# A wait on TensorE between the second and the third chunk of the first group's projections, in a fused three-layer attention kernel

**Profile.** One profiled execution on the slowest core, in us unless ns is written; L12 is line 12 of the kernel. 1 busy time (PEld: TensorE's weight loads), 2 busy tenths in 40 slices (PEclk: granted clock), 3 DMA queues, 4 the chain that ended last, 5 costly groups with the idle time before them and its releaser, 6 DMA issues.

```text
span 249.0 us, 8784 instructions; the slowest of 8 cores (248.1 to 249.0 us)
## 1 busy us (share of the span) xinstructions
PE 239.6 (96%) x3820; PEld 222.0 (89%) x3820; DVE 175.3 (70%) x366; ACT 156.1 (63%) x273; POOL 87.2 (35%) x94
## 2 busy tenths in 40 slices
PE   7899999999999999999999999998999999999991
PEld 7888999999998999999999999997999998998881
DVE  2877597477668837856794982669489476878985
ACT  3667976787577666757656784836916915824381
POOL 2048727628423540642133240225132411231342
PEclk9988888888888888888888888888999999999999
DMA  7599051043023000000000000000000000000002
GB/s 125 96 278 244 13 140 33 4 127 89 3 66 109 3 3 0 3 3 4 1 3 3 3 3 3 0 3 3 3 3 4 0 3 0 4 3 21 3 3 65
DMA packets 5768, 9.16 MB, mean 37 GB/s; under 512 B 1473, under 2 KB 3521, under 8 KB 5730
## 3 DMA queue, kind: packets, MB, share of 16 engines
q1 hardware_dynamic: 5730, 8.60, 13.5%
HBM read 8.07 MB, written 0.52 MB: 35 GB/s over the span
## 4 chain that ended last, share of the span: by engine, by line
PE 88%; DVE 8%; issue 1%; ACT 1%; POOL 1%; POOLq 0%; DVEq 0%; ACTq 0%
PE ps_ring L254 15%; PE ps_ring L255 14%; PE ps_ring L256 14%; PE ps_ring L697 10%; PE ps_o L660 7%; PE ps_ring L629 7%; PE ps_s L603 7%; PE ps_ring L563 3%; PE ps_s L618 3%; PE ps_o L515 2%; PE ps_ring L539 2%; PE ps_o L680 2%; PE ps_ring L532 1%; DVE prob L1098 1%; DVE smax L1091 1%
## 5 line engine op out<-in xcount | busy, mean ns | idle before, releaser
L1223 POOL TENSOR_TENSOR prob<-prob,ssum 128x1024 f32<-128x1024 f32 (+1 forms) x24 | 38.9, 1620 | 86.9 <-DVE ssum L1105 86.9
L811 ACT ACTIVATE qk<-ps_ring 128x512 f32<-128x512 f32 (+1 forms) x66 | 39.2, 595 | 20.9 <-PE ps_ring L256 20.8
L811 ACT ACTIVATE vt<-ps_ring 128x512 f32<-128x512 f32 x48 | 27.9, 597 | 6.0 <-PE ps_ring L256 5.7
L1091 DVE TENSOR_REDUCE smax<-ps_s 128x16 f32<-128x1024 f32 (+1 forms) x24 | 25.0, 1041 | 8.9 <-PE ps_s L603 7.1
L1103 DVE TENSOR_REDUCE ssum<-prob 128x16 f32<-128x1024 f32 (+1 forms) x24 | 24.7, 1031 | 4.8 <-ACT prob L841 4.7
L841 ACT ACTIVATE prob<-prob 128x1024 f32<-128x1024 f32 (+1 forms) x24 | 21.9, 914 | 9.6 <-DVE prob L1098 9.5
L1098 DVE TENSOR_TENSOR prob<-ps_s,smax 128x1024 f32<-128x1024 f32 (+1 forms) x24 | 25.1, 1044 | 0.7
L629 PE MATMUL ps_ring<-ident,prob 128*128 128x128 f32 x160 | 24.0, 296 | 0.0
L1001 DVE TENSOR_TENSOR ot_lo<-ps_o,ot_hi 128x512 fp32r<-128x512 f32 x32 | 20.4, 680 | 4.4 <-ACT ot_hi L811 4.3
L660 PEld LDWEIGHTS ps_o<-pt,vt 64*64 64x64 f32 x1024 | 18.4, 149 | 4.7 <-issue 3.6
L811 ACT ACTIVATE ot_hi<-ps_o 128x512 fp32r<-128x512 f32 x32 | 17.3, 593 | 8.1 <-PE ps_o L660 7.7
(11 more groups left out here) (147 smaller groups left out, 673.3 us busy)
## 6 DMA issues: line engine op xcount, KB each, us to landing
wo_raw<-in_wo SPq DMA_DIRECT2D x2, 512.0 KB, 6.3
raw_a<-in_wqk SPq DMA_DIRECT2D x3, 256.0 KB, 6.5
raw_a<-in_wv SPq DMA_DIRECT2D x1, 512.0 KB, 6.4
raw_b<-in_wq SPq DMA_DIRECT2D x1, 512.0 KB, 7.0
raw_a<-in_wq SPq DMA_DIRECT2D x1, 512.0 KB, 3.3
raw_b<-in_w_geglu SPq DMA_DIRECT2D x1, 512.0 KB, 3.4
raw_b<-in_wo SPq DMA_DIRECT2D x1, 512.0 KB, 6.9
kt<-in_ctx SPq DMA_DIRECT2D x1, 384.0 KB, 5.8
```

The lines of the kernel that those rows point to most:

```text
L811: return act.activation(dst, src, ACT.Copy)
L1091: dve.tensor_reduce(top, ps, AX_X, ALU.max).then_inc(max_done, 1)
L1223: pool.tensor_tensor(p, p, ssum[:, u % 2, 0:a.heads].unsqueeze(2).to_broadcast([P, a.heads, SEQ]), ALU.mult).then_inc(prob_ready, 1)
```

**Starting point.**

| what | us |
|---|---|
| measured time, median of 3 (lowest, highest) | 250.56 (250.47, 250.88) |
| time of the profiled execution | 250.75 |
| its span, slowest core (all: 248.1 to 249.0) | 249.0 |
| TensorE busy | 239.6 (96%) |
| VectorE busy | 175.3 (70%) |
| ScalarE busy | 156.1 (63%) |
| GpSimd busy | 87.2 (35%) |

**Computes.**

```python
def cross_attention(x, ctx, wq, wk, wv, wo, bo):          # 16 heads of 64
    q, k, v = x @ wq.T, ctx @ wk.T, ctx @ wv.T            # split into heads
    attn = softmax(einsum('bihd,bjhd->bhij', q, k) * 64 ** -0.5)
    return einsum('bhij,bjhd->bihd', attn, v) @ wo.T + bo

# layer 0: x (128, 64, 128), ctx (128, 64, 96)
x = cross_attention(layer_norm(x, ln1), layer_norm(x, ln1), ...1) + x   # self attention
x = cross_attention(layer_norm(x, ln2), ctx, ...2) + x                  # cross attention
x = geglu_ffn(layer_norm(x, ln3), ...) + x                              # 128 -> 2 x 512 -> 128
# layer 1: 8 heads of 128, with a mask over the keys
out = softmax_attention(x @ Wq, ctx @ Wk, ctx @ Wv, mask) @ Wo + x
return layer_norm(out, gamma, beta)
```

**Change tried.** Ahead of the third chunk (k = 2) of the first group's queries and keys, TensorE waits until the second chunk (k = 1) has been copied out of its PSUM bank. The bank that the third chunk writes is another one, and was free already. Nothing else is changed: the same matmuls, copies and transfers, in the same order on each engine.

```diff
                 if v == SELF.first and k % 2 == 0:
                     pe.wait_ge(self_low, k // 2 + 1)
+                if v == SELF.first and k == 2:
+
+                    ring_read(pe, [("query", v, 1)])
                 if v == CROSS.first and k == 0:
```

**Predicted.** TensorE, busy 96% of the span, was taken as the bound; a pause costing 1.70 to 1.94 us gave 250.56 + 1.8 = 252.4 us as likeliest. Expected was 252.3 us, between 250.6 and 253.3 us.

**After the run.** The edit saved 6.0% of the run time.

The changed kernel takes 235.48 us (235.40 to 235.76, five executions) against 250.63 us: a ratio of 0.940, 95% interval 0.939 to 0.941. It is 6% faster, where 0.7% slower was forecast. The profiled execution took 235.48 us, with a span of 233.7 us on its slowest core, core 5, and 232.4 to 233.7 us on all.

What follows compares the result with a forecast made beforehand.

Steps and rivals of the forecast that it cites:

- TensorE taken as the bound of the time: From the third chunk on, TensorE, busy 96% of the span, was said to recover early lost time hardly anywhere.
- The pause costs what it delays: Ahead of the third chunk, TensorE stands still 11.26 + 0.05 - 9.61 = 1.70 us, and everything behind moves by as much.
- The clock's fall comes at the same moment or moves with the work: Near 13.2 us: if the clock falls at the same moment, the loss is 1.94 us; if it moves back, 1.70 us.
- The rival on the other side: Pause delays the clock's fall by 20 us or more, 0.12 us back per microsecond: 249.8 us; faster overall given 0.15.
- The clock stays low through many short waits later on: Argument against the clock's fall being put off: later short waits leave the clock low; no size given.
- The fall to 1.2 GHz in the pause: Slow side: TensorE could drop to 1.2 GHz in the pause ahead of the third chunk, adding some 1.5 us.

Runs made afterwards that it cites:

- the first four runs: Real-operand fill in the changed kernel's pause, 251.88 us; wait two chunks later, 235.94; wait in second group, 251.57; kernel before without its identity matmuls, 251.63.

**Why the prediction was wrong.**

**What gained the time.** The main cause is TensorE's granted clock. Before, it fell from 1.00 to 0.81 of the full 2.4 GHz near 13 us and stayed there until about 173 us; after, it stays at 1.00 through all of that. The self and the cross attention, which are TensorE's queue almost without a break, shrink from 156.7 to 140.2 us between their first and last scores, and the kernel from 250.63 to 235.48 us. With the pause in place but filled by nine matmuls on real operands (weights and activations), the third chunk started just as late, the clock fell again and the kernel took 251.88 us; with four matmuls on the identity in the same place it took 235.65 us. The two kernels have the same waits and the same order of everything else and differ only in the fill (1.21 us and 1.05 us long), so the 16.2 us between them are due to what TensorE works on in that one microsecond. (They ran on two chips, on which the kernel before took 250.75 and 250.62 us.)

**TensorE taken as the bound of the time: right.** It was 96% busy before, and the shorter matmuls went almost wholly into the time; after, it still holds 73% of the chain of work that ended last, against 88%.

**The pause costs what it delays: right, but the term was too large.** The idle time ahead of the third chunk was forecast at 1.70 us, to be lost one for one; after, it was 0.96 us, and the third chunk started 1.13 us later than an unbroken sequence would have had it (10.68 - 8.04 - 1.51 us, the first two chunks' time before), and the first scores 1.0 us later (15.80 against 14.77 us). The end of VectorE's copy, 11.26 us, was read off core 0, on which the three weight splits ahead of it had to wait 0.60 us for ScalarE and ran from 8.64 to 10.66 us. On core 3 of the same execution they ran from 8.10 to 10.00 us and the copy ended at 10.60 us, though its first chunk began at the same time (8.11 against 8.10 us); after, on core 5, the splits ran from 8.03 to 9.92 us and the copy ended at 10.53 us. One core was taken for all eight. Where the gain is taken away, the price shows bare: 251.88 - 250.75 = 1.1 us with the real matmuls in the pause.

**The clock's fall comes at the same moment or moves with the work: this step failed.** The prediction took the fall as a fact of the kernel that a pause could shift by a microsecond or two, and priced the loss at 1.70 or 1.94 us by it. The fall doesn't move, it is missing. A break of 0.35 us is enough for that: with the third chunk waiting only for the weight splits, and not for the copy behind them, the kernel took 235.00 us.

**The rival on the other side was named, with the right quantity, and mis-sized.** It said that a pause might put the fall off by 20 us and give 249.8 us; that it might keep the fall away altogether was not said. The rate that it used, 0.12 us for each microsecond, was nearly right: 16.5 us over the 156.7 us of the self and the cross attention is 0.105. It is less than 0.12 because at the full clock TensorE has to wait more: of 141.8 us in that stretch it is idle for 2.8 us (14.2 to 156.0 us), against 0.6 of 158.3 us before (13.2 to 171.5 us); with these 2.2 us added, 18.7 of 158.3 us is 0.118. What was wrong was to stop at 20 us, where the slow stretch had some 160.

**"The clock stays low through many short waits later on": a misreading, and no argument.** This was set against the rival. There were not many waits: from 14.8 to 171.5 us TensorE of core 0 stood idle once, for 0.33 us at 169.4 us. The next idle time is this one, and the clock came back right behind it:

```profile
172.57 0.42 PE L254 MATMUL ps_ring<-fxt_hi,w_self_lo 128*128 128x256 f32 x1 [0.81 <-DVE fxt_lo L945]
```

```profile
172.75:173.00 0.25, 0.25 (x3) 0.81 0.00 0
173.00:173.25 0.25, 0.25 (x4) 0.89 0.00 0
173.25:173.50 0.25, 0.25 (x5) 1.00 0.00 0
```

(Length, TensorE's busy us, granted clock, DMA share, GB/s.) With the wait put into the second group instead, a pause of 0.78 us at 18 us, after the fall, left the clock at 0.81, and that kernel took 251.57 us; its clock came back near 175.7 us, some 2.4 us behind an idle time of 0.81 us at the same place of the program. So a pause of about 0.8 us did not bring the clock back in one place and stands just ahead of its return in another, and neither says whether a pause keeps it from falling.

**The fall to 1.2 GHz in the pause: did not come.** Behind the pause the first three matmuls took 0.43 us and the next three 0.34 us, which is the full clock's spacing (0.35 us). The fall did come on four cores when the matmuls on the identity ahead of the first chunk were left out, which gave TensorE 1.64 us of idle time there: on core 1 three matmuls then took 0.64 us.

What stays open is which quantity the chip weighs and over what; the runs only compare pauses, places and operands. Being busy is not enough to bring the clock down: after, TensorE of core 5 had no idle time at all from 24.3 to 75.2 us, in a mix of chunks, scores, transposes and values, and its clock stayed at 1.00. What makes the first dense stretch, eight chunks back to back, different from that one was not tried. How a shorter break than 0.35 us would do wasn't tried, nor a pause on one core of a pair alone.

**What to carry to other kernels.**

If the granted clock of an all-core kernel falls early and stays down, look at TensorE's first long dense stretch, and try a short break in it before tuning anything behind it: here 0.35 us of idle time bought 15.6 us, and nothing of the later program had to change. Put the break ahead of the fall: behind it, a pause of 0.78 us gave nothing. In a forecast, don't carry the clock of the old trace over to a kernel that changes what TensorE does shortly ahead of the fall; give "the fall doesn't come" a chance and a price of its own, from the length of the slow stretch.

**What the runs showed of the hardware that was not expected.**

- The clock falls by pairs of neighbouring cores. In every execution with its cores on record, cores 0 and 1, 2 and 3, 4 and 5, 6 and 7 were both up or both down, also when the other pair of their die was not: with the real fill, cores 2 and 3 ran at 0.997 and 1.000 and took 233.1 and 233.0 us, cores 0 and 1 at 0.874 and took 249.8 and 249.5 us. Since the slowest core counts, one fallen pair costs as much as four.
- A pair stayed up in 6 of 64 cases in the kernel before (16 executions of four pairs; 1 of 32 in the eight beside the first four runs, 5 of 28 in the seven on the other chip), in 2 of 20 with the real fill and in 1 of 20 with the pause after the fall; against 20 of 20 in the changed kernel and 16 of 16 each with the pause two chunks later, the short pause and the identity fill; and 19 of 24 without the matmuls on the identity ahead of the chunks. In the profiled execution of that last kernel, cores 0 and 2 did the unbroken eight chunks at the full clock beside a neighbour that did part of them at 1.2 GHz, and did not fall; cores 4 and 5, both at the full clock, did.
- It counts what TensorE works on, not only how busy it is: 1.05 us on the identity kept the clock up, 1.21 us on weights and activations in the same place did not. The two differ in values, shape and number type, and which of these counts was not tried. By the Trainium skill (TensorE: Matmul & The Clock Gate, section "Seeing it yourself"), a limiter on peak current takes a whole die to 13/16 of its clock once a third core of it runs dense matmuls, and depends on the data. The level of 0.81 agrees with the runs here, and the two fills fit the dependence on data without proving it; that the whole die falls does not agree, since single pairs fell, and here the measurement decides.
- The recorded clock does not always tell the 1.2 GHz level: without the matmuls on the identity ahead of the chunks, core 1 is shown at 0.50 while three matmuls take it 0.64 us, and core 6, with the same 0.64 us for three from 9 to 14 us, is shown at 1.00. The spacing of equal matmuls is the better witness.
